# Field pairs on one core: the last eight fields in jobs of eight fields by 16 inner values, two halves summed as one

## What was changed

Before, every pair of fields from different groups of four was in a quad job: 112 quad halves, 16 pair halves, 8 diag halves. Now quads only cover the first 24 fields (60 halves). A new "oct" job takes two of the first 24 fields against all of the last eight, with 32 of the 64 inner values (two quarters of 16, one in `prod0` and one in `prod1`); job `s = 0` has the first two quarters and `s = 1` the last two (48 halves). Each oct half has four chunks and an add on GpSimd; then an accumulating DMA adds the first oct's `prod0` to the second's, and one sum of eight matmuls, with four columns instead of two for each half, covers both. Pairs among the last eight fields are pair jobs (24 pair halves in all, with any two fields as mover and multiplier), the diag halves stay at 8. So there are still 496 chunks, and 116 sums instead of 136. The chunks that ScalarE and GpSimd take go from 29 to 39, of which five are in plain jobs; the adds of quads by DMA go from 34 to 33, of 60 quads, and 24 merges come to them; GpSimd's adds go from 78 to 75. `P0BUF` goes from 9 to 8, `MBUF` from 3 to 4, with slots given to multipliers by which comes free first, and `WLEAD` from 6 to 8.

```diff
-P0BUF = 9
+P0BUF = 8
-MBUF = 3
+MBUF = 4
-WLEAD = 6
+WLEAD = 8
...
+OCT = FIELDS - 8
+OCTS = range(OCT // 2 - 1, -1, -1)
+GROUPS = range(OCT // 4 - 1, 0, -1)
+PLAIN = [("pair", 15, 14), ("pair", 14, 12), ("pair", 14, 13), ("diag", 0, 0), ("pair", 15, 12), ("pair", 15, 13),
+         ("pair", 13, 12), ("pair", 11, 10), ("diag", 1, 0), ("pair", 9, 8), ("pair", 7, 6), ("diag", 2, 0),
+         ("pair", 5, 4), ("diag", 3, 0), ("pair", 3, 2), ("pair", 1, 0)]
...
 def jobs_in_order(b):
+    quads = [("quad", g, k) for g in GROUPS for k in (range(2 * g) if b == 0 else range(2 * g - 1, -1, -1))]
+    edge = 3
+    at = [edge + i * (len(quads) - 2 * edge) // (len(OCTS) - 1) for i in range(len(OCTS))]
+    items = []
+    for n, quad in enumerate(quads, 1):
+        items.append([quad])
+        items += [[("oct", s, OCTS[i]) for s in range(2)] for i in range(len(OCTS)) if at[i] == n]
+    spread = len(PLAIN) - b
...
+def merged_into_next(m):
+    return HALVES[m][0][:2] == ("oct", 0)
+def takes_a_merge(m):
+    return HALVES[m][0][:2] == ("oct", 1)
+SUMMED = [m for m in range(NH) if not merged_into_next(m)]
...
-DMA_ADDS = {m for n, m in enumerate(QUADS) if n >= 8 and n % 3 == 1}
-GPSIMD_MULTIPLIES = {m for n, m in enumerate(QUADS) if n and (n % 4 == 0 or n in (1, 2))}
+DMA_ADDS = {m for n, m in enumerate(QUADS) if 3 <= n < len(QUADS) - 3 and n % 5 in (1, 3, 4)}
+GPSIMD_MULTIPLIES = {m for n, m in enumerate(QUADS) if n < len(QUADS) - 3 and n % 5 in (1, 3, 4)}
+GPSIMD_MULTIPLIES |= {m for n, m in enumerate(m for m in range(NH) if not split(m)) if n % 6 == 2}
...
@@ scalar
+            act.wait_ge(ones_ready, 5)
+            for f in range(8):
+                rows = slice(16 * f, 16 * f + 16)
+                act.dma_start(ones_oct[rows, 28 + f % 4:29 + f % 4], ones_pair[rows, 30:31]).then_inc(ones_oct_ready, 16)
...
@@ gpsimd
+                if takes_a_merge(m):
+                    pool.wait_ge(added, gpsimd_adds_before(m + 1))
+                    first = prod0[:, (m - 1) % P0BUF].rearrange("p c a n -> p (c a n)")
+                    pool.dma_start(total, first, accum_op=ALU.add).then_inc(merged[MERGES.index(m) % 2], 16)
...
@@ tensor, sum_half
                 if job[0] == "quad":
                     wait_for_add(m)
-                    ones = ones_quad
+                    ones = ones_quad[:, 30 - 2 * place:62 - 2 * place]
+                elif job[0] == "oct":
+                    if m == MERGES[0]:
+                        pe.wait_ge(ones_oct_ready, 16 * 8)
+                    pe.wait_ge(merged[MERGES.index(m) % 2], 16 * (MERGES.index(m) // 2 + 1))
+                    ones = ones_oct[:, 28 - 2 * place:60 - 2 * place]
...
@@ tensor, the order of sums
-                while summed < m and summed + lag_of(summed) <= m:
-                    sum_half(summed)
+                while SUMMED[summed] < m and SUMMED[summed] + lag_of(SUMMED[summed]) <= m:
+                    sum_half(SUMMED[summed])
                     summed += 1
```

More of the change, by code:

```diff
@@ L21 @@
 LEAD = 8
-WLEAD = 6
+WLEAD = 8
 SCRATCH = 8192
+OCT = FIELDS - 8
+OCTS = range(OCT // 2 - 1, -1, -1)
+GROUPS = range(OCT // 4 - 1, 0, -1)
 DIAG = [(12, 13, 14, 15), (8, 9, 10, 11), (4, 5, 6, 7), (0, 1, 2, 3)]
-PLAIN = [("pair", 7), ("diag", 0), ("pair", 6), ("diag", 1), ("pair", 5), ("pair", 4), ("diag", 2), ("pair", 3),
-         ("pair", 2), ("diag", 3), ("pair", 1), ("pair", 0)]
+PLAIN = [("pair", 15, 14), ("pair", 14, 12), ("pair", 14, 13), ("diag", 0, 0), ("pair", 15, 12), ("pair", 15, 13),
+         ("pair", 13, 12), ("pair", 11, 10), ("diag", 1, 0), ("pair", 9, 8), ("pair", 7, 6), ("diag", 2, 0),
+         ("pair", 5, 4), ("diag", 3, 0), ("pair", 3, 2), ("pair", 1, 0)]
 def jobs_in_order(b):
-    quads = [("quad", g, k) for g in range(FIELDS // 4 - 1, 0, -1)
-             for k in (range(2 * g) if b == 0 else range(2 * g - 1, -1, -1))]
-    spread = len(PLAIN) if b == 0 else len(PLAIN) - 1
+    quads = [("quad", g, k) for g in GROUPS for k in (range(2 * g) if b == 0 else range(2 * g - 1, -1, -1))]
[6 more added lines that the diff above has]
+    spread = len(PLAIN) - b
     out = []
-    for n, job in enumerate(quads, 1):
-        out.append(job)
-        out += [PLAIN[i] for i in range(len(PLAIN)) if min((i + 1) * len(quads) // spread, len(quads)) == n]
+    for n, item in enumerate(items, 1):
+        out += item
+        out += [PLAIN[i] for i in range(len(PLAIN)) if min((i + 1) * len(items) // spread, len(items)) == n]
     return out
@@ L52, with split, summed_through @@
 NJ = len(JOBS)
-GROUPS_OF_SUMS = -(-NH // PLACES)
+def split(m):
+    return HALVES[m][0][0] in ("quad", "oct")
+def merged_into_next(m):
[3 more added lines that the diff above has]
+SUMMED = [m for m in range(NH) if not merged_into_next(m)]
+PLACE_OF = {}
+group, place = 0, 0
+for m in SUMMED:
+    width = 2 if takes_a_merge(m) else 1
+    if place + width > PLACES:
+        group, place = group + 1, 0
+    PLACE_OF[m] = (group, place)
+    place += width
+GROUPS_OF_SUMS = group + 1
+def summed_through(group):
+    return sum(PLACE_OF[m][0] <= group for m in SUMMED)
 QUAD_CHUNKS = [(0, 0), (0, 1), (1, 0), (1, 1)]
@@ L60, in chunks_of, with split_before @@
 def chunks_of(m):
-    return QUAD_CHUNKS if HALVES[m][0][0] == "quad" else PLAIN_CHUNKS
+    return QUAD_CHUNKS if split(m) else PLAIN_CHUNKS
 CHUNKS = [(m, h, c) for m in range(NH) for h, c in chunks_of(m)]
+SPLIT = [m for m in range(NH) if split(m)]
 QUADS = [m for m in range(NH) if HALVES[m][0][0] == "quad"]
+MERGES = [m for m in range(NH) if takes_a_merge(m)]
 def chunks_before(m):
     return sum(len(chunks_of(p)) for p in range(m))
-def quads_before(m):
-    return sum(q < m for q in QUADS)
-DMA_ADDS = {m for n, m in enumerate(QUADS) if n >= 8 and n % 3 == 1}
-GPSIMD_MULTIPLIES = {m for n, m in enumerate(QUADS) if n and (n % 4 == 0 or n in (1, 2))}
+def split_before(m):
+    return sum(q < m for q in SPLIT)
+DMA_ADDS = {m for n, m in enumerate(QUADS) if 3 <= n < len(QUADS) - 3 and n % 5 in (1, 3, 4)}
+GPSIMD_MULTIPLIES = {m for n, m in enumerate(QUADS) if n < len(QUADS) - 3 and n % 5 in (1, 3, 4)}
+GPSIMD_MULTIPLIES |= {m for n, m in enumerate(m for m in range(NH) if not split(m)) if n % 6 == 2}
 def by_gpsimd(m, h, c):
@@ L95, in gpsimd_adds_before @@
 def gpsimd_adds_before(m):
-    return sum(q < m and q not in DMA_ADDS for q in QUADS)
+    return sum(q < m and q not in DMA_ADDS for q in SPLIT)
 def dma_adds_before(m, buf):
-    return sum(q < m and q in DMA_ADDS and n % P1BUF == buf for n, q in enumerate(QUADS))
+    return sum(q < m and q in DMA_ADDS and n % P1BUF == buf for n, q in enumerate(SPLIT))
 def movers_of(job):
@@ L106, in movers_of @@
         return DIAG[job[1]]
-    return (job[2] if job[0] == "quad" else 2 * job[1],)
+    return (job[2],)
 MULTIPLIERS = []
@@ L123, in halves_with_multiplier, with halves_with_pair_multiplier @@
     return [m for m in range(NH) if HALVES[m][0][0] != "pair" and multiplier_of(m) == i]
+SLOT_OF, NUMBER_OF, BEFORE = [], [], []
+occupants = [[] for _ in range(MBUF)]
+for i in range(len(MULTIPLIERS)):
+    slot = min(range(MBUF), key=lambda s: halves_with_multiplier(occupants[s][-1])[-1] if occupants[s] else s - MBUF)
+    SLOT_OF.append(slot)
+    NUMBER_OF.append(len(occupants[slot]))
+    BEFORE.append(occupants[slot][-1] if occupants[slot] else None)
+    occupants[slot].append(i)
 def halves_with_mover(k, b):
     return [m for m in range(NH) if HALVES[m][1] == b and k in movers_of(HALVES[m][0])]
-def half_with_pair_multiplier(k, b):
-    return HALVES.index((("pair", k // 2), b)) if k % 2 else None
+def halves_with_pair_multiplier(k, b):
+    return [m for m in range(NH) if HALVES[m][1] == b and HALVES[m][0][:2] == ("pair", k)]
 def loads_in_order():
@@ L143, in loads_in_order @@
                 continue
-            users = halves_with_mover(k, b) + ([half_with_pair_multiplier(k, b)] if k % 2 else [])
+            users = halves_with_mover(k, b) + halves_with_pair_multiplier(k, b)
             free = 0
             if b:
-                free = max(halves_with_mover(k, 0) + ([half_with_pair_multiplier(k, 0)] if k % 2 else []))
+                free = max(halves_with_mover(k, 0) + halves_with_pair_multiplier(k, 0))
             out.append((max(free, min(users) - LEAD), min(users), ("x", k, b)))
     for i in range(1, len(MULTIPLIERS)):
-        free = halves_with_multiplier(i - MBUF)[-1] if i >= MBUF else 0
+        free = halves_with_multiplier(BEFORE[i])[-1] if BEFORE[i] is not None else 0
         need = halves_with_multiplier(i)[0]
@@ L183, in build @@
         ones_pair = sb("ones_pair", [128, 62])
+        ones_oct = sb("ones_oct", [128, 60])
         tps = ctx.enter_context(nc.psum_tensor("tps", [128, TBUF, 2, CH], f32))
@@ L193, in build @@
         ones_ready = sem("ones_ready")
+        ones_oct_ready = sem("ones_oct_ready")
         t_ready = sem("t_ready")
@@ L199, in build @@
         dma_added = [sem(f"second_products_{s}_added_by_dma") for s in range(P1BUF)]
```

(87 more changed lines are left out.)

## What the kernel has to compute

```python
row, col = np.triu_indices(32, k=1)
p = x[:, row]
q = x[:, col]
out = jnp.einsum('bni,oni,bno->bn', p, kernel, q)
```

## Baseline

| | |
|---|---|
| time, median of three (lowest to highest) | 571.61 us (571.15 to 574.27) |
| profiled execution: its time, its span | 572.25 us, 570.4 us |
| TensorE (PE) busy | 558.0 us, 98%, 10112 records |
| weight loads (PEld) busy | 203.4 us, 36% |
| VectorE (DVE) busy | 534.9 us, 94%, 468 instructions |
| GpSimd (POOL) busy | 455.8 us, 80%, 152 instructions |
| ScalarE (ACT) busy | 41.2 us, 7% |
| chain that ended last | PE 98%, DMA 1% |
| granted TensorE clock | full speed throughout |

### Its profile

The page is one execution under the profiler, slowest core; times in us unless marked ns, Lnnn a source line. Parts: engine busy times, 40 slices in busy tenths (PEclk is TensorE's granted clock), DMA queues, the critical chain, the costliest instruction groups (busy, mean ns, idle before and its releaser), DMA issues.

```text
span 570.4 us, 21500 instructions
## 1 busy us (share of the span) xinstructions
PE 558.0 (98%) x10112; PEld 203.4 (36%) x10112; DVE 534.9 (94%) x468; ACT 41.2 (7%) x47; POOL 455.8 (80%) x152
## 2 busy tenths in 40 slices
PE   5999999999999999999999999999999999999987
PEld 1222334333333333444433333333335433344432
DVE  3999999999999999999999999999999999999975
ACT  1100000000010001000000000000010000100000
POOL 1999999959777797688878778697777977778593
PEclk9999999999999999999999999999999999999999
DMA  8961186845764745849999557574595475863632
GB/s 283 404 247 53 38 207 133 224 103 155 196 152 95 218 99 115 216 114 302 338 339 285 136 113 193 129 182 99 113 259 128 107 173 113 217 179 76 178 78 74
DMA packets 38201, 97.87 MB, mean 172 GB/s; under 512 B 3936, under 2 KB 21344, under 8 KB 33760
## 3 DMA queue, kind: packets, MB, share of 16 engines
q0 software_dynamic: 4896, 35.65, 31.4%
q1 hardware_dynamic: 30768, 56.37, 29.6%
q10 hardware_dynamic: 2448, 4.46, 2.1%
HBM read 56.10 MB, written 4.72 MB: 107 GB/s over the span
## 4 chain that ended last, share of the span: by engine, by line
PE 98%; DMA 1%; DVE 0%; issue 0%; ACT 0%; SPq 0%; DVEq 0%
PE tps L362 74%; PE rps L429 21%; PE tps L370 2%; DMA xs<-x_t 1%; DVE prod L463 0%; DVE sums L468 0%; ACT sums L293 0%; SPq L246 0%; DVEq L461 0%
## 5 line engine op out<-in xcount | busy, mean ns | idle before, releaser
L463 DVE TENSOR_TENSOR prod<-tps,mult 128x1024 f32<-128x1024 f32 x435 | 497.7, 1217 | 29.5 <-PE tps L362 28.3
L362 PE MATMUL tps<-xs,weights 64*32 64x512 f32 x7680 | 455.7, 593 | 6.7 <-DMA xs<-x_t 5.1
L349 POOL TENSOR_TENSOR prod<-prod 128x2048 f32<-128x2048 f32 x78 | 358.1, 4606 | 88.0 <-DVE prod L463 85.9
L362 PEld LDWEIGHTS tps<-xs,weights 64*32 64x32 f32 x7680 | 151.6, 106 | 279.4 <-DVE prod L463 136.3
L429 PE MATMUL rps<-prod,ones_quad 64*32 64x512 f32 x1792 | 124.4, 589 | 1.9 <-issue 1.8
L335 POOL TENSOR_TENSOR prod<-prod,mult 128x1024 f32<-128x1024 f32 x29 | 71.2, 2456 | 4.7 <-ACT prod L303 4.7
L303 ACT ACTIVATE prod<-tps 128x1024 f32<-128x1024 f32 x29 | 29.7, 1025 | 438.6 <-PE tps L362 438.6
L429 PEld LDWEIGHTS rps<-prod,ones_quad 64*32 64x32 f32 x1792 | 39.1, 107 | 61.3 <-issue 56.3
L347 POOL DMA_DIRECT2D prod<-prod x34 | 29.7, 874 | 14.3 <-DVE prod L463 11.0
L463 DVE TENSOR_TENSOR prod<-tps,xs 128x1024 f32<-128x1024 f32 x32 | 37.6, 1217 | 1.7 <-PE tps L362 1.7
L429 PE MATMUL rps<-prod,ones_pair 64*32 64x512 f32 x384 | 26.3, 590 | 0.0
(11 more groups left out here) (3 smaller groups left out, 0.3 us busy)
## 6 DMA issues: line engine op xcount, KB each, us to landing
prod<-prod POOLq DMA_DIRECT2D x34, 1024.0 KB, 9.2
mult<-x_multipliers SPq DMA_DIRECT2D x21, 1024.0 KB, 6.7
xs<-x_t SPq DMA_DIRECT2D x31, 512.0 KB, 12.9
weights<-w_t SPq DMA_DIRECT2D x112, 128.0 KB, 5.6
sums_t<-sums ACTq DMA_DIRECT2D x17, 256.0 KB, 7.2
weights<-w_t SPq DMA_DIRECT2D x24, 64.0 KB, 4.9
mult<-x_multipliers SPq DMA_DIRECT2D x4, 256.0 KB, 4.6
xs<-x_t SPq DMA_DIRECT2D x2, 256.0 KB, 4.0
```

The source lines that it names most:

```text
L349: nc.gpsimd.tensor_tensor(total, total, other, ALU.add).then_inc(added, 1)
L362: last = nc.tensor.matmul(tps[32 * q:32 * q + 32, buf, row, :], weights[E * row:E * row + E, slot, at:at + 32], x_part(row, k, c), start=T ...
L463: nc.vector.tensor_tensor(into, tps[:, i % TBUF], multiplier(m, h, c), ALU.mult).then_inc(prod_ready, 1)
```

## On the chip

The kernel now needs 1.1% more time.

The changed kernel takes 577.55 us (median of four, 576.73 to 579.7) against 571.75 us before (four, 571.15 to 574.27): the ratio is 1.0106, with a 95% interval of 1.0071 to 1.0141. It is slower by about 1%. The profiled execution has a span of 576.0 us against 570.4.

What follows compares the result with a forecast made beforehand. The prediction took TensorE to set the pace, with VectorE close behind: 571.6 us, less 17.2 for 20 fewer groups of matmuls, plus 4 for waits between engines, gave 558 us, 8 times in 10 between 550 and 570.

Steps and rivals of the forecast that it cites:

- the change of batch half: The stretch with DMA engines already at 0.97 without a TensorE wait; predicted to run over and spread out, no time given.
- The saving on TensorE: Sums cut from 136 to 116, so TensorE loses 20 of 632 groups: 17.2 us, all on the path setting the end.
- Almost level: VectorE's multiplies at 523 us against 528 us on TensorE, with an oct pair leaning on the three PSUM buffers.
- the step that failed: Less slack between TensorE, VectorE and GpSimd was to cost some waits, put at 4 us.
- The rival that was named: Merges queue, land late, and TensorE waits about 0.8 us for each of 24: 577 us; chance of slower 0.09.
- GpSimd and the DMA queue: GpSimd at 491 us, no longer than TensorE; the queue's 57 DMA accumulations, up from 34, at 300 us.

## Review

### Why the prediction was wrong

**The main cause.** The change saves 20 groups of eight matmuls, 17.15 us of TensorE's work. Its losses (over all groups, the time from one start to the next beyond the 0.8575 us that a group needs) rise by 23.1 us, from 19.2 to 42.4. Of that 14.6 us come all along, in longer runs of chunks without a sum, in which TensorE goes at the pace of VectorE; 6.8 us are a stall at the change of batch half, where TensorE waits for loads that land later beside the merging DMAs (with the merges left out 6.1 of the 6.8 us are gone); 1.7 us lie at the start and the end. That makes the kernel 1.06% slower (577.55 us against 571.75).

**The saving on TensorE: the size was right, the value was not.** The prediction took 20 x 0.862 = 17.2 us for fewer sums, and put all of it on the path to the end, because the sums stand in TensorE's own order. The groups of eight matmuls fell from 632 to 612 as counted. But a sum was also the time in which VectorE caught up. VectorE needs 1.13 us from one multiply to the next, TensorE 0.8575 us for a chunk, and three PSUM buffers lie between them; a sum occupies TensorE for 0.8575 us and asks for no buffer. Before, a sum followed nearly every four chunks, and 20 chunks stood fifth or later since the last sum; with the sums of first octs gone there were 96, and they lost 23.7 us instead of 3.9. With the merges left out and the 24 sums put back (20.6 us of matmuls), the kernel took 575.47 us against 570.53 without them: 16 us of that work was free by these times, 12.5 us by the losses in the traces of the two.

**"Almost level" was right, and its price was the step that failed.** The prediction saw VectorE at 523 us against TensorE at 528, and that an oct pair leans on the three PSUM buffers, and put 4 us on all waits between engines. The losses rose by 23.1 us; those in which TensorE waited for VectorE to free a buffer rose by 15.5, from 11.1 to 26.6, though a multiply took no longer (1218 ns on average, 1217 before). With VectorE's multiplies of octs cut to half the width from the 21st half on (the other half of their products is left out), and nothing else changed, the kernel took 561.34 us instead of 577.55, and the chunks fifth or later since a sum lost 6.0 us instead of 23.7. That this time is near the 558 us predicted is no support for the prediction: VectorE has less work in it, and the stall at the change of batch half (8.0 us) is still there. Totals of two engines that differ by 1% say nothing on what they wait for each other: the unit to look at is the run of chunks between two sums, 8 x 1.13 us on VectorE against 8 x 0.8575 us on TensorE, which is 2.2 us apart, and from the fifth chunk on the buffers no longer hid it. The Trainium skill, "PSUM — Partial Sum Buffer", section "Specifications (TRN2)", gives 8 banks of 2 KiB per partition; by that, the three buffers of 1024 float32 values and the sums' 1024 fill PSUM, and a fourth buffer isn't there to be had. No run here tried one.

**The change of batch half was named, but not priced.** The prediction said that the loads there would run over and spread out, and gave that no time. TensorE stood still for some 4 us while it waited for a load of x, then worked at a granted clock of 0.53 over 3.3 us, and the stretch from 289 to 339 us lost 7.7 us instead of 0.95. With the merges left out (and with them the products of the first octs) it lost 1.6 us, and the whole kernel took 7 us less. Loading x earlier moved the wait to the weights and made the kernel 3.5 us slower still, at 581.07 us. The Trainium skill, "DMA: Bandwidth & Descriptors", section "Queues, rings and completion order", says that a DMA engine takes turns between the queues that have work, packet by packet. The trace agrees in so far as loads landed later with the merges in the other queue: weights issued from about 270 to 315 us landed after at most 32.6 us with them and 23.2 us without. The turns themselves no run shows, and the number of accumulations isn't all: before the change, with 34 of them against 33 without merges, it was at most 14.2 us.

**The rival that was named came out at the right time for the wrong reason.** It had merges land too late and TensorE wait 0.8 us for each, 577 us in all. All 24 had landed at least 1.09 us before TensorE came to their sums, and without merges the stretch from 350 to 500 us was as slow (2672 records in 150 us, against 2662 with them and 2752 before the change). That the rival's 577 us is the time measured is luck: the merges cost their time through the loads, in one place.

**GpSimd and the DMA queue were sized well, and neither set the pace.** GpSimd was put at 491 us and was busy for 487.1; the queue of accumulations took 52.6% of 576.0 us, 303 us, against 300 forecast. In all TensorE's weight loads waited 1.9 us for GpSimd's adds and 1.6 us for accumulating DMAs.

### What to carry to other kernels

Where a consumer is slower per tile than its producer and only few buffers lie between them, other work of the producer between tiles is not overhead but the time in which the consumer catches up: before taking it out, count the tiles in a row that will then stand without it, and compare both paces over that run, not over the kernel. A first test costs one edit: halve the consumer's work on those tiles, or put the removed work back; if the time barely follows the work, it was free. And more traffic on a second DMA queue was paid here where the loads are crowded, so look at the fullest stretch rather than at the mean.

### What the runs showed of the hardware that was not expected

GpSimd's multiply grew slower with more accumulating DMAs: 2456 ns with the 34 of before the change, 2650 ns with 57, and 2454 ns with 33 and otherwise the instructions of the changed kernel, by the costliest groups of the kernel without merges:

```profile
L404 POOL TENSOR_TENSOR prod<-prod,mult 128x1024 f32<-128x1024 f32 x35 | 85.8, 2454 | 0.0
```

What makes it slower was not looked into. The busy time of TensorE hardly shows waits of under a microsecond: with 17 us less work it fell by 1.3 us, and its share of the window from 350 us on stayed above 99%.
